# One block for linear attention and autocorrelation, with the first transforms placed inside the last linear sequence

## What was changed

Both sublayers now stand in one block, written by one function, `linear_and_correlation`. What was in the second block follows in each engine's list behind the linear sublayer's, with no barrier between. On three engines the order changes. DVE computes the EARLY variance before the step of sequence 14 rather than after it, then normalises sequences 0 to 3 for the autocorrelation between that step and the last one. PE makes `transform(0)` behind `attend(15)`, the first four products of `project(0)` behind `numerator(15)`, `transform(1)` behind `turn_y(15)` and the first four of `project(1)` behind `out(15)`; the value products of both, whose banks the linear sublayer holds until the end, come after its last `finish`. SP issues `ro.load` right behind `au.load`. ACT's and POOL's instructions keep their order. In the new code the names that clashed are changed (`n_au`, `inv_dft`, `au_prepare`, `au_finish`, `wo_out`, `au_var`, `ro_var`).

```diff
             @block.sync
             def _(sp):
+                au.load(sp, a)
                 ro.load(sp, a)
                 for g in range(2, groups):
                     sp.wait_ge(c_turned, Q * (g - 1))
...
             @block.vector
...
                 with dve.Fori(1, B - 2) as b:
                     step(b)
-                step(B - 2, left=1)
-                variance(core, dve, EARLY, next_var)
-                step(B - 1, left=0)
-                gate(B - 1)
-                finish(B - 1)
-                dve.wait_ge(stat, B)
+                dve.wait_ge(stat, EARLY.stop)
+                variance(core, dve, EARLY, next_var)
+                step(B - 2, left=1)
...
+                dve.wait_ge(next_rstd, 2)
+                au_prepare(0, 0)
+                gate(B - 2)
+                decay(B - 1)
+                finish(B - 2)
+                divide(B - 1)
+                gate(B - 1)
+                finish(B - 1)
+                dve.wait_ge(stat, B)
+                variance(core, dve, LATE, au_var)
+                au_prepare(1, 1)
+                dve.wait_ge(au_rstd, 2)
...
             @block.tensor
...
-                step(B - 1, left=0)
-                out(B - 1)
...
+                def project(b, first, last):
...
+                            (bank_vs, zc[:, b % 2, SIN, :], wv, spectra, 5 * g))[first:last]:
...
+                    if last == 6:
+                        mm.then_inc(projected, 1)
+                attend(B - 1)
+                transform(0)
+                out(B - 2)
+                numerator(B - 1)
+                project(0, 0, 4)
+                turn_y(B - 1)
+                transform(1)
+                out(B - 1)
+                project(1, 0, 4)
+                pe.wait_ge(gated, B)
+                pe.wait_ge(x_done, B)
+                project(0, 4, 6)
+                transform(2)
+                project(1, 4, 6)
+                for b in range(2, B):
+                    if b + 1 < B:
+                        transform(b + 1)
+                    project(b, 0, 6)
...
 def decoder(nc, a, out):
...
         au = AutoMem(core)
-        linear_attention(core, lin, au, a)
         ro = RouteMem(core)
-        autocorrelation(core, au, ro, a)
+        linear_and_correlation(core, lin, au, ro, a)
         experts(core, ro, a, out)
```

More of the change, by code:

```diff
@@ L869, in linear_attention @@
         "gated out_done x_done")
+    (au_var, au_rstd, au_stat, ro_var, ro_rstd, au_normed, q_turned, c_turned, zq_copied, zc_copied, projected,
+     spectra, odd_done, even_done, diff_done, summed, corr_done, corr_copied, top, idx, coded, w_sum, w_exp,
+     kernels, k_turned, k_copied, k_spec, k_spec_copied, biased, y_cos_done, y_sin_done, conv_done, o_done,
+     o_copied, wo_done, au_x_done) = core.sems(
+        "au",
+        "var rstd stat ro_var ro_rstd normed q_turned c_turned zq_copied zc_copied projected spectra "
+        "odd_done even_done diff_done summed corr_done corr_copied top idx coded w_sum w_exp kernels "
+        "k_turned k_copied k_spec k_spec_copied biased y_cos_done y_sin_done conv_done o_done o_copied "
+        "wo_done x_done")
+    groups = B // Q
     bank_q, bank_k, bank_g, bank_v = core.bank[0:4]
@@ L899, in _ @@
                 au.load(sp, a)
+                ro.load(sp, a)
+                for g in range(2, groups):
+                    sp.wait_ge(c_turned, Q * (g - 1))
+                    au.load_ctx(sp, a, g)
+                sp.wait_ge(ro.loaded, 16 * 13)
             @block.vector
@@ L984, in _ @@
                 dve.wait_ge(stat, B)
+                variance(core, dve, LATE, au_var)
+                au_prepare(1, 1)
+                dve.wait_ge(au_rstd, 2)
+                for g in range(groups):
+                    correlate(g, g % 2)
+                    if g + 2 < groups:
+                        dve.wait_ge(q_turned, Q * (g + 1))
+                        au_prepare(g + 2, g % 2)
+                    head_sums(g, g % 2)
+                for i in range(HALVES):
+                    dve.wait_ge(corr_copied, i + 1)
+                    dve.max(top_v[:, i, :], corr[:, i, :]).then_inc(top, 1)
@@ new lines, in _ @@
+                dve.wait_ge(top, HALVES)
+                for i in range(HALVES):
+                    dve.max_index(top_i[:, i, :], top_v[:, i, :], corr[:, i, :]).then_inc(idx, 1)
+                dve.tensor_tensor(w[:, :, :], top_v[:, :, 0:TOP], top_v[:, :, 0:1].to_broadcast([128, HALVES, TOP]),
+                                  ALU.subtract).then_inc(coded, 1)
+                dve.wait_ge(idx, HALVES)
+                dve.tensor_copy(lag[:, :, :], top_i[:, :, :]).then_inc(coded, 1)
+                dve.wait_ge(w_exp, 1)
@@ new lines, in _ @@
+                for i in range(HALVES):
+                    for k in range(TOP):
+                        dve.tensor_scalar(pick[:, i, k, :], iota[:, :], lag[:, i, k:k + 1], w[:, i, k:k + 1],
+                                          ALU.is_equal, ALU.mult).then_inc(kernels, 1)
+                count = HALVES * TOP
+                for step in (2, 1):
+                    dve.wait_ge(kernels, count)
+                    dve.tensor_tensor(pick[:, :, 0:step, :], pick[:, :, 0:step, :], pick[:, :, step:2 * step, :],
+                                      ALU.add).then_inc(kernels, 1)
+                    count += 1
@@ new lines, in convolve, with au_finish @@
+                def convolve(g):
+                    seqs = slice(Q * g, Q * g + Q)
+                    dve.wait_ge(y_cos_done, g + 1)
+                    dve.wait_ge(y_sin_done, g + 1)
+                    dve.tensor_tensor(y_cos[:, seqs, :], y_cos[:, seqs, :], y_sin[:, seqs, :], ALU.add)\
+                        .then_inc(conv_done, 1)
+                def au_finish(g):
+                    dve.wait_ge(wo_done, Q * (g + 1))
+                    dve.tensor_tensor(core.x[:, Q * g:Q * g + Q, :], four(core.bank[2 + g % 2][:, :]),
+                                      core.x[:, Q * g:Q * g + Q, :], ALU.add).then_inc(au_x_done, 1)
+                    dve.wait_ge(au_x_done, g + 1)
+                    for b in range(Q * g, Q * g + Q):
+                        dve.bn_stats(core.stats[:, b, :], core.x[:, b, :]).then_inc(au_stat, 1)
@@ new lines, in _ @@
+                dve.wait_ge(k_spec_copied, 2)
+                dve.wait_ge(biased, B)
+                by_head(dve, y_cos, v_cos, 0, 0, y_cos_done)
+                for g in range(1, groups):
+                    by_head(dve, y_cos, v_cos, 0, g, y_cos_done)
+                    convolve(g - 1)
+                convolve(groups - 1)
+                for g in range(groups):
+                    if g == groups - 1:
+                        dve.wait_ge(au_stat, EARLY.stop)
+                        variance(core, dve, EARLY, ro_var)
+                    au_finish(g)
@@ L986, in _ @@
+                dve.wait_ge(au_stat, B)
             @block.gpsimd
@@ L990, in _ @@
                 inverse_deviation(core, pool, EARLY, next_var, next_rstd)
-                pool.wait_ge(next_rstd, 2)
+                inverse_deviation(core, pool, LATE, au_var, au_rstd)
+                for g in range(groups):
+                    par = g % 2
+                    pool.wait_ge(spectra, 5 * g + 2)
+                    if g >= 2:
+                        pool.wait_ge(summed, g - 1)
+                    pool.tensor_tensor(even[:, par, :, :], q_cas[:, :, :], k_even[:, :, :], ALU.mult)\
+                        .then_inc(even_done, 1)
+                    pool.wait_ge(odd_done, g + 1)
+                    pool.wait_ge(even_done, g + 1)
+                    pool.tensor_tensor(even[:, par, :, :], even[:, par, :, :], odd[:, par, :, :], ALU.subtract)\
+                        .then_inc(diff_done, 1)
+                pool.wait_ge(au_normed, B)
+                with pool.Fori(0, B) as b:
+                    pool.tensor_tensor(core.x[:, b, :], core.x[:, b, :], out_bias[:, :], ALU.add).then_inc(biased, 1)
+                pool.wait_ge(k_spec_copied, 2)
+                for g in range(groups):
+                    by_head(pool, y_sin, v_sin, 1, g, y_sin_done)
+                inverse_deviation(core, pool, EARLY, ro_var, ro_rstd)
+                pool.wait_ge(ro_rstd, 2)
             @block.scalar
@@ L1424, in transform @@
                               start=True, stop=True).then_inc(c_turned, 1)
-                def project(b):
+                def project(b, first, last):
                     g, i = b // Q, b % Q
                     cols = slice(i * D, (i + 1) * D)
-                    pe.wait_ge(zq_copied, b + 1)
-                    pe.wait_ge(zc_copied, b + 1)
+                    if first == 0:
+                        pe.wait_ge(zq_copied, b + 1)
+                        pe.wait_ge(zc_copied, b + 1)
                     for bank, z, wgt, reader, place in (
@@ L1476, in out @@
                     if i == 0 and g >= 2:
-                        pe.wait_ge(x_done, g - 1)
+                        pe.wait_ge(au_x_done, g - 1)
```

(4 more changed lines are left out.)

356 lines of the change are left out of this document (143 added, 213 removed).

## The computation

```
x = x + _L1_attn_ref(_layernorm(x), ...)              # gated linear attention, 8 heads of 64
    q, k = phi(x @ W_Q.T), phi(x @ W_K.T);  v = x @ W_V.T         # phi = elu + 1
    S_t = gamma * S_{t-1} + k_t v_t;  num = q_t S_t;  den = q_t z_t + EPS
    y = (num / den) * sigmoid(x @ W_g_w.T + W_g_b);  return y @ W_O.T
x = x + _L1_xattn_ref(_layernorm(x), ctx_1024, ...)   # autocorrelation, 16 heads of 8
    Q = x @ Wq + bq;  K = ctx @ Wk + bk;  V = ctx @ Wv + bv
    corr = irfft(rfft(Q) * conj(rfft(K)));  mean over a head's 8 features
    the 4 best lags, softmax of their values, sum of V rolled by these lags
    return out @ Wo + bo
x = x + _L1_ffn_ref(_layernorm(x), ...)               # routed experts
```

## Where the time went without the edit

| | |
|---|---|
| median of three runs | 579.97 us |
| profiled execution, its own time / its span | 579.76 / 578.0 us |
| PE, DVE, ACT, POOL busy | 81%, 59%, 43%, 36% |
| linear attention, first to last instruction of its last `finish` | 222.3 to 360.7 us |
| autocorrelation, first normalisation to last `bn_stats` | 361.2 to 439.6 us |

### One profiled run, no edit

The page is one execution under the profiler, slowest core; times in us unless marked ns, Lnnn a source line. Parts: engine busy times, 40 slices in busy tenths (PEclk is TensorE's granted clock), DMA queues, the critical chain, the costliest instruction groups (busy, mean ns, idle before and its releaser), DMA issues. The chain is left out here.

```text
span 578.0 us, 13410 instructions
## 1 busy us (share of the span) xinstructions
PE 470.6 (81%) x5196; PEld 376.8 (65%) x5196; DVE 342.1 (59%) x938; ACT 246.8 (43%) x530; POOL 207.0 (36%) x230
## 2 busy tenths in 40 slices
PE   2899999999994997999999997999266443499960
PEld 1587777777773676899889996878255432367640
DVE  5566777777763342666666665363777577745113
ACT  4777676666552434555455551322022200145430
POOL 3557767799403322300000001121643100557740
PEclk9899999999997897999999997898667555589995
DMA  7980322200000002000000000400003400124516
GB/s 221 384 313 32 109 78 75 76 3 2 4 2 1 0 0 84 2 0 0 0 0 0 0 0 2 105 18 1 0 1 135 162 2 0 30 74 121 146 35 222
DMA packets 26793, 35.25 MB, mean 61 GB/s; under 512 B 5292, under 2 KB 18808, under 8 KB 26488
## 3 DMA queue, kind: packets, MB, share of 16 engines
q1 hardware_dynamic: 23720, 30.28, 16.3%
q0 software_dynamic: 1280, 2.71, 1.7%
q10 hardware_dynamic: 1744, 1.58, 0.8%
HBM read 28.97 MB, written 5.58 MB: 60 GB/s over the span
## 5 line engine op out<-in xcount | busy, mean ns | idle before, releaser
L473 DVE TENSOR_REDUCE at_nmax<-bank 128x4 bf16<-128x512 f32 x128 | 82.4, 685 | 43.8 <-PE bank L569 43.8
L413 ACT ACTIVATE at_p<-bank 128x512 f32<-128x512 f32 x128 | 69.3, 596 | 38.1 <-PE bank L588 38.1
L95 POOL TENSOR_TENSOR var<-var,eps 128x12 f32<-128x12 f32 (+1 forms) x8 | 1.7, 210 | 176.3 <-DVE var L88 176.3
L582 PE MATMUL bank<-ident_b,at_nmax 128*128 128x128 bf16 x512 | 42.6, 221 | 4.4 <-DVE at_nmax L473 3.7
L582 PEld LDWEIGHTS bank<-ident_b,at_nmax 128*128 128x128 bf16 x512 | 30.7, 98 | 18.9 <-issue 9.3
L1687 POOL DMA_INDIRECT mo_rows<-mo_table,mo_src_row x20 | 23.2, 1159 | 44.0 <-DVE mo_dst_row L2023 39.2
L608 PE MATMUL bank<-at_p,at_v 128*32 128x128 f32 x1024 | 34.6, 276 | 0.9 <-DVE x L490 0.9
L1855 PE MATMUL bank<-mo_w,mo_h 128*128 128x128 f32 (+1 forms) x192 | 33.8, 298 | 0.3
L1855 PEld LDWEIGHTS bank<-mo_w,mo_h 128*128 128x128 f32 (+1 forms) x192 | 23.8, 175 | 12.2 <-issue 7.5
L1081 PE MATMUL bank<-li_v,li_am 128*128 128x65 f32 x256 | 30.4, 272 | 0.5 <-issue 0.5
L1081 PEld LDWEIGHTS bank<-li_v,li_am 128*128 128x128 f32 x256 | 29.9, 192 | 0.7 <-issue 0.7
(11 more groups left out here) (279 smaller groups left out, 1224.7 us busy)
## 6 DMA issues: line engine op xcount, KB each, us to landing
fo_w<-in_up_stages SPq DMA_DIRECT2D x9, 512.0 KB, 9.4
fo_w<-in_down_stages SPq DMA_DIRECT2D x9, 512.0 KB, 4.4
at_k_ctx<-in_ctx_heads SPq DMA_DIRECT2D x1, 4096.0 KB, 21.8
mo_w<-in_L_ffn_W SPq DMA_DIRECT2D x16, 256.0 KB, 3.2
mo_planes<-mo_zeros SPq DMA_DIRECT2D x1, 2048.0 KB, 7.5
mo_table<-mo_n SPq DMA_DIRECT2D x1, 1088.0 KB, 4.0
x<-in_x SPq DMA_DIRECT2D x4, 256.0 KB, 3.5
au_ctx<-in_ctx SPq DMA_DIRECT2D x4, 256.0 KB, 3.4
```

What stands on the lines that cost most here:

```text
L413: act.activation(m.p[:, s % 2, J * g:J * g + J, :], bank_t[g][:, :].rearrange("p (j t) -> p j t", j=J), ACT.Exp, scale=scale).then_inc(exp ...
L473: dve.tensor_reduce(m.nmax[:, J * g:J * g + J], bank_s[g % 2][:, :].rearrange("p (j t) -> p j t", j=J), AX.X, ALU.max, negate=True).then_i ...
L582: pe.matmul(bank_t[g][:, j * T:(j + 1) * T], m.nmax[:, h:h + 1].to_broadcast([T, T]), core.ident_b[:, :], start=(j == 0), stop=False, skip ...
```

## Expected

PE bounds the linear loop; at the border PE and DVE wait for each other and PE's clock halves. 579.76 - 6.92 = 572.84, against the median 573.05, stated as 572.9 us; range 570.2 to 576.0.

## Measured

The edit saved 1.1% of the run time.

The changed kernel takes 572.12 us (median of 14 runs, 569.5 to 577.36) against 579.22 us of the kernel before (median of 14, 576.49 to 585.04). The ratio is 0.9885 with a 95% interval of 0.9849 to 0.9921, 4.6 to 8.7 us less. The profiled execution has a span of 570.4 us against 578.0.

A forecast was written before the change was run, and what follows sets the result against it.

The forecast's parts named there:

- The distance: From the start of `attend(15)` to that of `transform(3)`, across the border of the sublayers: 12.02 us instead of 18.94, 6.92 less.
- The clock through the border: PE's granted clock between the sublayers stays full, no loss taken; bounds 0 to 4.9 us.
- the cross-check: Second account of the border's 6.92 us: 4.6 from barrier, first normalisation and low clock, 2.3 from autocorrelation work in PE's waits.
- The costs taken as nothing: Moved variance, moved loads and later DVE and POOL work around the border: each taken as 0 us.
- The early variance: EARLY variance one sequence up, ahead of the gate of 13: taken as 0, bounds 0 to 1.0 us.
- The loads: 13 `ro` loads moved to the start of the linear block: neither gain nor cost, bounds -0.2 to +0.3 us.
- The later sums of DVE and POOL: LATE variance, its power and normalisations 4 to 7 behind the last addition: some 2.5 us needed, cost 0.
- (1): Clock lost at the border: briefly, +1.66 us, 574.5, chance 0.17; throughout, +4.9 us, 577.7, chance 0.05.
- (4): Clock doesn't come back behind the border, kernel slower by over 0.5%, 583 us or more; chance 0.03.
- (3): Work inserted on PE delays `out(14)`, `out(15)` and the numerator by all of it: 1.8 us more, 574.7; chance 0.07.
- (2): Clock loss near 400 us, late in the autocorrelation, goes since all is shifted: -1.66 us, 571.2; chance 0.12.

## Afterwards

### Why the prediction was right, and where its parts were off

- *The distance.* Forecast 12.02, measured 11.95 and 11.94. By steps from `attend(15)`: `out(14)` 1.99 forecast, 2.06 measured; addition 3.28 and 3.15; numerator 3.66 and 3.54; `turn_y(15)` 6.98 and 6.87; `out(15)` 8.37 and 8.30; `transform(3)` 12.02 and 11.95. The method, walking PE's new list with distances taken from the old trace, held to 0.13 us in every step. The total is a little better than its parts, by luck: `out(14)` to the addition took 1.09 and not 1.29. In the old trace DVE's `decay` ended last before the addition (352.44 against 352.36 for its start), in the new one DVE waits 0.61 for PE. The other distances came up to 0.07 longer than forecast and made up most of it.
- *The clock through the border.* Taken as full, and it was, in every profile with work in the waits. My reason, that the work is dense enough there, isn't shown: the kernel with the transforms alone has the same wait of 1.35 us behind the numerator in which the clock fell before, and keeps it. Products in the waits kept the clock in all seven profiles that have them; how much of them it takes stays open.
- *What the gain consists of.* Here the cross-check was mis-sized. It gave 3.3 to the clock (0.51 + 0.82 + 2.0), 1.3 to barrier and first normalisation, 2.3 to hidden work. Measured: clock 2.7 to 3.2, barrier 0.3 to 0.8, hidden work 3.5. Part of this is a matter of where a wait is counted: the 3.5 hold 0.69 for the first normalisation and ACT's copies, which the cross-check put to the barrier and to the clock. The barrier was read as the whole distance from the addition to the first transform; most of that stays without a barrier, since DVE still has its statistics and a normalisation to do and PE to wait for it. And at the low clock the removed wait didn't arrive in full: `transform(0)` came 0.54 us sooner (11.14 after `attend(15)`, not 11.68) and `transform(3)` 0.34, since more of the products ran before the clock came back, 15.5 after `attend(15)` with and without the barrier.
- *The costs taken as nothing.* The early variance: `attend(14)` to `attend(15)` is 7.94, before 7.95. The loads: nothing, by experiment. The later sums of DVE and POOL: `correlate` of group 0 comes 4.68 after `transform(3)` (367.12), as before (373.56 to 368.89, 4.67).
- *The rivals.* The clock lost in the border (1), and not coming back (4), happened in none of the profiles of the changed order. My argument against (4), that the clock was back "at once" in 365 to 370, misread the row: in stretches of 1 us it is 0.50 from 362 to 365 with PE busy 1.00 of each. That the change hides nothing (3) fell with the 3.47. The loss near 400 (2) went in the changed kernel's profile and came back in that of the variant with `out(14)` first: 2 of 9 profiles have it, 1.66 us each time, so it isn't shown to be an effect of the change, and the profiled difference of 7.6 holds it. The forecast against the median, 572.9, lies 0.8 over 572.12, well within the spread of the runs. Nearly all of it is the starting point: the median of the kernel before was 579.97 by three runs and is 579.22 by 14.

### What to carry to other kernels

Where a pipelined loop drains, its last iteration can be a chain between two engines. Here TensorE paid twice: it waited, and then ran what followed at half clock. Independent work of the next stage put into those waits, in the very order of the list, recovered most of the first and all of the second. The new order could be costed from distances in the old trace, each step to 0.13 us and the whole to 0.07. Put the insert behind the product that another engine waits for, not ahead of it, and look to its operands: keep the normalisations that it needs from standing ahead of the chain's own steps on DVE. Both together gave 0.66 us here.

### What the runs showed of the hardware that was not expected

- 14 useless products (28 PE instructions) in the waits made the kernel before 2.73 us faster from `attend(15)` to `transform(3)`, by keeping the granted clock at 1.00 where it had been 0.52.
- The clock fell inside a wait of PE of 1.35 us in the kernel before and in the one block with the old order, and stayed at 1.00 through a wait as long in the kernel with the transforms alone.
- The clock can be lost without an idle gap of note: in 2 of 9 profiles (near 400 us in the kernel before, near 393 in the variant with `out(14)` first) PE's waits ahead of it were 0.24 us at a time. The Trainium skill (TensorE: Matmul & The Clock Gate, A second HAM failure mode: psum-queue depth-cycling) describes such losses with frequent micro-idles, for bf16 products of 512 columns. These two profiles have the small waits as well, with float32 products. But the other seven have the same products and the same waits of 0.24 us there and keep the clock, so what decides it stays open.
